# Message stages: inverse roots of the layer norms by Newton steps on VectorE, and moments of the first norm kept from the first stage

### Which function is being tuned?

```python
edge_index = jnp.stack([src, dst])
xn = _layernorm(x, axis=-1)
x = x + _L0_gnn_ref(xn, edge_index, ...) + _L0_mix_ref(xn[None], ...)[0]

# _L0_gnn_ref: 3 layers of graph attention over 125,000 edges and 6,250 loops
h = (x @ w).reshape(N, H, HD)
e = jax.nn.leaky_relu(s[src] + d[dst], negative_slope=0.2)
m = jax.ops.segment_max(e, dst, num_segments=N)
ex = jnp.exp(e - m[dst])
denom = jax.ops.segment_sum(ex, dst, num_segments=N)
alpha = ex / (denom[dst] + 1e-16)
out = jax.ops.segment_sum(h[src] * alpha[:, :, None], dst, num_segments=N)

# _L0_mix_ref: linear attention, two layer norms, a feed-forward of 1,024
k_phi, q_phi = _phi(k), _phi(q)
kv = jnp.einsum('blhd,blhe->bhde', k_phi, v)
k_sum = k_phi.sum(axis=1)
z = 1.0 / (jnp.einsum('blhd,bhd->blh', q_phi, k_sum) + 1e-06)
out = jnp.einsum('blhd,bhde,blh->blhe', q_phi, kv, z)
x = _layernorm(x + out, ln1_g, ln1_b)       # (x - mu) * rsqrt(var + 1e-5) * g + b
ff = jax.nn.relu(x @ W1 + b1) @ W2 + b2
x = _layernorm(x + ff, ln2_g, ln2_b)
```

### What does the change do?

The Sqrt on ScalarE and the reciprocal on VectorE are replaced by an initial guess from the bits of the variance (5 operations on VectorE) and three Newton steps (3 operations each). In `MixPairs` one such series serves both norms that are left there. `MixSums` writes mean and inverse root of the first norm into `moments`, a buffer that lasts for all three stages; `MixPairs` reads them there, and no longer works out statistics of its input. To make room, `zeros` becomes a view of `onehot`.

```diff
+class InverseRoot:
+
+
+    PER = 14
+    PARTS = ("guess", "step1", "step2", "step3")
+
+    def __init__(self, space, n):
+        self.v, self.half, self.root, self.t = (space.sb(f"root_{x}", [P, n]) for x in ("v", "half", "y", "t"))
+        self.bits = space.sb("root_bits", [P, n], I32)
+        self.count = Count(space.nc.vector, space.sem("root_dve"))
+
+    def enter(self, n):
+        self.count.base, self.count.n = n * self.PER - self.PER, 0
+
+    def part(self, nc, name, variance):
+
+        c, v, half, root, t, bits = self.count, self.v, self.half, self.root, self.t, self.bits
+        if name == "guess":
+            c.done(nc.vector.tensor_scalar(v[:, :], variance, LN_EPS, None, ALU.add))
+            c.done(nc.vector.tensor_scalar(half[:, :], v[:, :], -0.5, None, ALU.mult))
+            c.done(nc.vector.tensor_single_scalar(bits[:, :], v[:, :].bitcast(I32), 1, ALU.arith_shift_right))
+            c.done(nc.vector.tensor_copy(t[:, :], bits[:, :]))
+            c.done(nc.vector.tensor_scalar(root[:, :].bitcast(I32), t[:, :], -1.0, float(0x5F3759DF), ALU.mult, ALU.add))
+        else:
+            c.done(nc.vector.tensor_tensor(t[:, :], root[:, :], root[:, :], ALU.mult))
+            c.done(nc.vector.tensor_tensor(t[:, :], t[:, :], half[:, :], ALU.mult))
+            c.done(nc.vector.scalar_tensor_tensor(root[:, :], t[:, :], 1.5, root[:, :], ALU.add, ALU.mult))
...
-    DVE_AT = {0: "stats", 4: "add", 2: "aggr", 9: "scale", 19: "neg", 24: "phi"}
-    ACT_AT = {6: "root", 13: "turn", 19: "va0", 21: "exp", 23: "va1"}
+    DVE_AT = {0: "stats", 2: "aggr", 3: "guess", 4: "add", 5: "step1", 6: "step2", 7: "step3", 9: "scale", 19: "neg", 24: "phi"}
+    ACT_AT = {13: "turn", 19: "va0", 21: "exp", 23: "va1"}
...
+        elif name == "guess":
+            dve.wait_ge(self.s_mv, n)
+            self.inverse.enter(n)
+            self.inverse.part(nc, name, self.mv[:, :, 1])
+        elif name in InverseRoot.PARTS:
+            self.inverse.part(nc, name, None)
         elif name == "scale":
-            dve.wait_ge(self.s_std, n)
-            nc.vector.reciprocal(self.rstd[:, :], self.std[:, :]).then_inc(self.s_rstd, 1)
-            dve.wait_ge(self.s_rstd, n)
+            rstd = self.inverse.root
             for j in range(PAIR):
-                last = nc.vector.tensor_scalar(self.rest[:, 0, j, :], self.x[:, j, :], self.mv[:, j, 0:1], self.rstd[:, j:j + 1],
+                last = nc.vector.tensor_scalar(self.rest[:, 0, j, :], self.x[:, j, :], self.mv[:, j, 0:1], rstd[:, j:j + 1],
                                                ALU.subtract, ALU.mult)
             last.then_inc(self.s_xn, 1)
+            pair = bass.ds(it[0] * (2 * PAIR) + self.pair_no(it, t // WINDOW) * PAIR, PAIR)
+            nc.vector.tensor_copy(self.moments[:, 0, pair], self.mv[:, :, 0])
+            nc.vector.tensor_copy(self.moments[:, 1, pair], rstd[:, :])
...
-        if name == "root":
-            act.wait_ge(self.s_mv, n)
-            nc.scalar.activation(self.std[:, :], self.mv[:, :, 1], ACT.Sqrt, bias=keep["eps"][:, 0:1]).then_inc(self.s_std, 1)
-        elif name == "turn":
+        if name == "turn":
...
-    DVE_AT = {0: ["stats0"], 2: ["aggr0"], 11: ["scale0"], 19: ["neg"], 20: ["pos"], 22: ["phi"], 24: ["z"], 26: ["att"],
-              32: ["add2"], 33: ["stats2"], 34: ["aggr2"], 35: ["add1"], 36: ["stats1"], 37: ["aggr1"], 38: ["centre1"], 40: ["centre2"],
+    DVE_AT = {9: ["scale0"], 19: ["neg"], 20: ["pos"], 22: ["phi"], 24: ["z"], 26: ["att"],
+              32: ["add2"], 33: ["stats2"], 34: ["aggr2"], 35: ["add1"], 36: ["stats1"], 37: ["aggr1"], 38: ["centre1", "guess"], 39: ["step1"], 40: ["centre2"], 41: ["step2"], 42: ["step3"],
               44: ["finish1"], 46: ["finish2"], 48: ["total"]}
-    ACT_AT = {8: ["root0"], 15: ["turn"], 20: ["exp"], 30: ["att_turn"], 41: ["root1", "root2"], 48: ["y1_turn"],
+    ACT_AT = {15: ["turn"], 20: ["exp"], 30: ["att_turn"], 48: ["y1_turn"],
               50: ["relu0"], 52: ["relu1"], 55: ["relu2"], 1: ["relu3"]}
...
+        nc.vector.memset(self.mv[:, :, :, :], 1.0).then_inc(self.s_ones, 1)
+        dve.wait_ge(self.s_ones, 1)
...
-            if name == "stats0":
+            if name == "scale0":
                 dve.wait_ge(self.s_x, it[0] * 16 + (it[1] + 1) * 16)
-                self.statistics(0, self.x)
-            elif name == "aggr0":
-                self.aggregate(dve, 0, n)
-            elif name == "scale0":
-                self.invert(dve, 0, n)
-                dve.wait_ge(self.s_rstd[0], n)
                 for i in range(PAIR):
-                    last = nc.vector.tensor_scalar(self.xn[:, i, :], self.x[:, i, :], self.mv[0][:, i, 0:1], self.rstd[0][:, i:i + 1],
-                                                   ALU.subtract, ALU.mult)
+                    mean, rstd = (self.moments[:, j, bass.ds(it[0] * PAIR + ((self.first_pair + it[1]) * PAIR + i), 1)] for j in range(2))
+                    last = nc.vector.tensor_scalar(self.xn[:, i, :], self.x[:, i, :], mean, rstd, ALU.subtract, ALU.mult)
                 last.then_inc(self.s_xn, 1)
+            elif name == "guess":
+                if tags != "back":
+                    dve.wait_ge(self.s_mv[0], it[0] + (it[1] + 1))
+                if tags != "front":
+                    dve.wait_ge(self.s_mv[1], it[0] + it[1])
+                self.inverse.enter(it[0] + (it[1] + 1))
+                self.inverse.part(nc, name, self.mv[:, :, :, 1].rearrange("p j i -> p (j i)"))
+            elif name in InverseRoot.PARTS:
+                self.inverse.part(nc, name, None)
...
-                self.invert(dve, 1, n)
-                self.finish(dve, 1, n, self.y1, self.rows["ln1_b"]).then_inc(self.s_y1, 1)
+                self.finish(dve, 0, n, self.y1, self.rows["ln1_b"]).then_inc(self.s_y1, 1)
...
-                self.invert(dve, 2, n)
-                self.finish(dve, 2, n, self.y2, self.rows["ln2_b"]).then_inc(self.s_y2a, 1)
+                self.finish(dve, 1, n, self.y2, self.rows["ln2_b"]).then_inc(self.s_y2a, 1)
...
-    def invert(self, dve, j, n):
-        dve.wait_ge(self.s_std[j], n)
-        self.nc.vector.reciprocal(self.rstd[j][:, :], self.std[j][:, :]).then_inc(self.s_rstd[j], 1)
...
     def finish(self, dve, j, n, out, shift):
         dve.wait_ge(self.s_cen[j], n)
-        dve.wait_ge(self.s_rstd[j], n)
         for i in range(PAIR):
-            last = self.nc.vector.scalar_tensor_tensor(out[:, i, :], out[:, i, :], self.rstd[j][:, i:i + 1], shift[:, :], ALU.mult, ALU.add)
+            last = self.nc.vector.scalar_tensor_tensor(out[:, i, :], out[:, i, :], self.inverse.root[:, j * PAIR + i:j * PAIR + i + 1], shift[:, :], ALU.mult, ALU.add)
...
-            if name.startswith("root"):
-                j = int(name[4:])
-                act.wait_ge(self.s_mv[j], n)
-                nc.scalar.activation(self.std[j][:, :], self.mv[j][:, :, 1], ACT.Sqrt, bias=self.keep["eps"][:, 0:1]).then_inc(self.s_std[j], 1)
-            elif name == "turn":
+            if name == "turn":
...
-        zeros = sb("zeros", [P, GAT_SUM])
+        zeros = onehot[:, 0:3, :].rearrange("p k e -> p (k e)")[:, 0:GAT_SUM]
...
+            moments = space.sb("moments", [P, 2, N_TILES])
```

More of the change, by code:

```diff
@@ L1066, in pair_pe, with __init__ @@
         last.then_inc(self.s_sum, 1)
+class InverseRoot:
[19 more added lines that the diff above has]
+            c.done(nc.vector.scalar_tensor_tensor(root[:, :], t[:, :], 1.5, root[:, :], ALU.add, ALU.mult))
 class MixSums:
-    DVE_AT = {0: "stats", 4: "add", 2: "aggr", 9: "scale", 19: "neg", 24: "phi"}
-    ACT_AT = {6: "root", 13: "turn", 19: "va0", 21: "exp", 23: "va1"}
+    DVE_AT = {0: "stats", 2: "aggr", 3: "guess", 4: "add", 5: "step1", 6: "step2", 7: "step3", 9: "scale", 19: "neg", 24: "phi"}
+    ACT_AT = {13: "turn", 19: "va0", 21: "exp", 23: "va1"}
     PE_AT = {8: "turn0", 9: "turn1", 13: "k0", 14: "k1", 15: "v0", 16: "v1", 26: "kv0", 27: "kv1"}
-    def __init__(self, nc, space, io, dram, keep, cfg, kv_sum, ones):
+    def __init__(self, nc, space, io, dram, keep, cfg, kv_sum, moments, ones):
         sb, sem = space.sb, space.sem
-        self.nc, self.keep, self.kv_sum, self.ones = nc, keep, kv_sum, ones
+        self.nc, self.keep, self.kv_sum, self.moments, self.ones = nc, keep, kv_sum, moments, ones
+        self.inverse = InverseRoot(space, PAIR)
         self.wk, self.wv = sb("wk", [P, HALVES, D]), sb("wv", [P, HALVES, D])
@@ L1087, in __init__ @@
         self.stats, self.mv = sb("stats", [P, PAIR, 6]), sb("mv", [P, PAIR, 2])
-        self.std, self.rstd = sb("std", [P, PAIR]), sb("rstd", [P, PAIR])
         self.bank = [space.ps(f"side{i}", [P, 512]) for i in range(3)]
-        (self.s_w, self.s_x, self.s_stats, self.s_go, self.s_mv, self.s_std, self.s_rstd, self.s_xn, self.s_xt, self.s_xtc, self.s_k, self.s_v,
+        (self.s_w, self.s_x, self.s_stats, self.s_go, self.s_mv, self.s_xn, self.s_xt, self.s_xtc, self.s_k, self.s_v,
```

(53 more changed lines are left out.)

### Where does the old version spend its time?

The page is one execution under the profiler, slowest core; times in us unless marked ns, Lnnn a source line. Parts: engine busy times, 40 slices in busy tenths (PEclk is TensorE's granted clock), DMA queues, the critical chain, the costliest instruction groups (busy, mean ns, idle before and its releaser), DMA issues. The chain is left out here.

```text
span 7389.1 us, 97178 instructions
## 1 busy us (share of the span) xinstructions
PE 5320.2 (72%) x22394; PEld 3792.3 (51%) x22394; DVE 4943.2 (67%) x13271; ACT 4113.9 (56%) x13250; POOL 3955.3 (54%) x3916
## 2 busy tenths in 40 slices
PE   1758888743888887458888623999987787777578
PEld 1635555423555554435555313888873565555335
DVE  5556666675777777847777677667662587778673
ACT  4458888854889897459898752333335322111132
POOL 3277777746777775677777740000000577777322
PEclk7768888876989998669999866999998898888789
DMA  6244444425444443354444422000007534333302
GB/s 173 75 134 117 117 118 119 110 84 151 117 120 119 121 119 91 114 146 119 122 117 120 111 80 89 26 17 17 26 18 266 183 114 127 106 108 98 95 14 77
DMA packets 492152, 774.74 MB, mean 105 GB/s; under 512 B 86183, under 2 KB 367736, under 8 KB 491704
## 3 DMA queue, kind: packets, MB, share of 16 engines
q0 software_dynamic: 168240, 452.12, 22.4%
q1 hardware_dynamic: 323607, 319.65, 13.8%
HBM read 634.42 MB, written 146.27 MB: 106 GB/s over the span
## 5 line engine op out<-in xcount | busy, mean ns | idle before, releaser
L1681 POOL DMA_INDIRECT gm_got<-scratch_feat,keep_src_tab x2520 | 2533.1, 1005 | 785.0 <-issue 682.9
L1892 ACT ACTIVATE gm_got<-gm_got 128x64 f32<-128x64 f32 x10080 | 2453.8, 335 | 6.1 <-DVE gm_got L1815 6.1
L1940 PE MATMUL gm_bank<-gm_got,gm_onehot 128*128 128x264 f32 x5040 | 1803.0, 464 | 390.8 <-DVE gat_acc L1838 232.6
L1838 DVE TENSOR_TENSOR gat_acc<-gat_acc,gm_bank 128x264 f32 x2520 | 1073.0, 426 | 510.6 <-PE gm_bank L1940 237.3
L1940 PEld LDWEIGHTS gm_bank<-gm_got,gm_onehot 128*128 128x128 f32 x5040 | 942.1, 216 | 919.4 <-DVE gat_acc L1838 365.4
L1014 POOL DMA_INDIRECT mix1a_got<-scratch_rel_feat,layer_rel_tab x240 | 240.9, 1004 | 1390.7 <-issue 1389.5
L1014 POOL DMA_INDIRECT mix1b_got<-scratch_rel_feat,layer_rel_tab x600 | 613.0, 1022 | 190.4 <-issue 185.2
L1064 PE MATMUL mix1b_m_bank<-mix1b_got,mix1b_onehot 128*128 128x256 f32 x1200 | 387.0, 456 | 169.2 <-DVE layer_acc L1041 140.1
L1845 DVE TENSOR_TENSOR gm_onehot<-keep_iota_row,keep_dst_tab 128x896 f32<-128x896 f32 x360 | 389.7, 1082 | 28.2 <-PE gm_bank L1940 24.4
L1064 PEld LDWEIGHTS mix1b_m_bank<-mix1b_got,mix1b_onehot 128*128 128x128 f32 x1200 | 244.2, 222 | 281.1 <-DVE mix1b_onehot L1021 180.7
L3085 PE MATMUL moe_third<-moe_w_high,moe_cuts 128*128 128x256 f32 x1600 | 317.8, 291 | 29.4 <-DVE moe_xh L2971 29.4
(11 more groups left out here) (563 smaller groups left out, 11070.6 us busy)
## 6 DMA issues: line engine op xcount, KB each, us to landing
scratch_rel_feat<-rel_out SPq DMA_DIRECT2D x50, 1024.0 KB, 6.2
gm_got<-scratch_feat,keep_src_tab POOLq DMA_INDIRECT x2520, 2.8
gm_flags<-scratch_flags SPq DMA_DIRECT2D x90, 280.0 KB
gf_feat<-scratch_feat SPq DMA_DIRECT2D x75, 256.0 KB, 4.1
gf_old<-scratch_hidden SPq DMA_DIRECT2D x75, 256.0 KB, 4.5
scratch_hidden<-gf_h SPq DMA_DIRECT2D x75, 256.0 KB, 3.7
scratch_feat<-gf_row SPq DMA_DIRECT2D x50, 260.0 KB, 3.4
gm_x<-scratch_x SPq DMA_DIRECT2D x50, 256.0 KB
```

Source lines behind the costliest of these rows:

```text
L1681: nc.gpsimd.indirect_dma_start(out=got[:, place // GROUPS, place % GROUPS * GROUP + j, 0:GAT_ROW], out_offset=None, in_=dram["feat"][layer ...
L1838: nc.vector.tensor_tensor(a, a, bank[j % BANKS][:, 0:GAT_SUM], ALU.add).then_inc(s_acc, 1)
L1892: last = nc.scalar.activation(rows, rows, ACT.Copy, scale=got[:, b, i, D + h:D + h + 1])
L1940: nc.tensor.matmul(bank[i % BANKS][:, 0:GAT_SUM], onehot[:, i % HOTS, :], got[:, v[1] % B, i, :], start=True, stop=True).then_inc(s_sum, 1)
```

### How long did it take before?

| what | value |
|---|---|
| median time, 3 executions | 7402.55 us (7400.4 to 7408.89) |
| profiled execution: its time, span | 7390.92 us, 7389.1 us |
| busy over the span: PE, DVE, ACT, POOL | 72%, 67%, 56%, 54% |
| granted TensorE clock, mean | 0.85 |
| ACT Sqrt, 128x2 (L1463) | x75, mean 291 ns |
| DVE reciprocal, 128x2 (L1435), 1900 to 2900 us | x39, mean 151 ns |
| DVE statistics of an input tile (L1423), 1900 to 2900 us | x26, mean 415 ns |
| gathers of the message stages (L1681) | x2520; 1900 to 2900 us: 952/957/2080 ns shortest/median/longest |

### Did it help?

Slower: a run takes 0.58% more time than it did.

The kernel after takes 7444.06 us (median of 8 executions, 7435.54 to 7464.97) against 7402.25 us before: the ratio is 1.0058, with a 95% interval of 1.0047 to 1.0069. It is 42 us slower, beyond the range that was predicted.

What follows compares the result with a forecast made beforehand. GpSimd's issue of 2,520 gathers, 1.31 us each, was taken to bound the message stages, and no term acted on it. Only about 3 us of drain counted as gain, giving 7399 us, between 7380 and 7416.

Steps and rivals of the forecast that it cites:

- Step 1: Message stages: GpSimd issues row gathers 1.30 and 1.31 us apart without slack and sets the pace; VectorE waits 93.6 us for them.
- Step 2: ScalarE in the message stages: 221 us of table loads and square roots go, and the time saved becomes idle time.
- Step 3: Message stages: ScalarE saves 221 us, VectorE gains 133 us gross, neither counted; only about 3 us of drain counts.
- 133 us of new VectorE work in 50 visits: VectorE's pair visits: 14 operations at 0.19 us with the wait, gross, beside the path in an engine 66% to 73% busy.
- gain of 3 us from the drain behind the last gather: After the last gather: some 48 steps paced by ScalarE and VectorE shorten by about 3 us, mostly in the second stage.
- Step 4: Gathers: VectorE's new order stretches them, losing a tenth to a fifth of 126 us again, 7420 us; chance of slower 0.15.

### Why was the prediction wrong?

The forecast was no change: 7399 us, in a range of 7380 to 7416. The time is 7444.06 us, against 7402.25 us before (ratio 1.0058, 1.0047 to 1.0069).

**The main cause** is the Newton series itself. (A message stage has 30 windows; a window's softmax weights are worked out in parts A to E, of which A needs the window's gathers; the side work does one pair of node tiles in one window in the first stage and in two windows in the others, with one series a pair.) The series puts 14 dependent VectorE operations, 0.2 us apart, into an in-order queue that in two of three message stages had 1.9 us to spare behind the series' place, and in the first about none. With one Newton step for three (8 operations) the kernel took 7393.80 us, with three 7444.06, with each step done twice (23 operations) 7539.89. With Sqrt and reciprocal back and only the moments kept it took 7393.22 us. So the moments cost nothing, and the series costs all of it, by its last two steps.

**Step 1: "GpSimd runs flat out, and VectorE's operations are beside the path." This failed.** The reading was right as far as it went: each gather started 0.30 us after the one before had ended, and VectorE waited 93.6 us in 27 windows of the second stage for them. But each of those waits is also the measure of what VectorE may be late by. They came in turns of 5.0 and 1.9 us, the mean of 3.5 us hid this, and the series stands just ahead of the short one. In the second stage, from softmax part A to part E of a pair's second window, VectorE needs 15.8 us before, 17.6 with one step, 19.4 with three and 21.2 with six, and a window then takes 36.87, 36.72, 37.56 and 38.75 us (means of 20 windows of that stage). The first 1.8 us are free; the next 1.8 us cost 1.7 us a pair, and the 1.9 us beyond cost 2.4. With 3.5 us more from A to E and 1.9 us of room, 1.6 us a pair and 41 us in 25 pairs would be lost in these two stages, by estimate; 35 us were. After the change, part A waits for gathers in 14 windows of that stretch, where it was 27, and GpSimd waits up to 1.3 us for a freed slot. In the first stage part A had waited 5.1 us in all from 500 to 1400 us, so there was next to nothing to fill, and the series stands at steps 3 to 7, straight ahead of part A at step 8. Some room came from the table loads that had gone: with one step this stage took 1091.0 us, 1.2 us less than before, and part A waited 32.6 us; with three it took 1104.8 us, and part A waited 0.8 us. With the table loads put back beside the series, that stage grew from 1092.2 to 1153.0 us: 60.8 us in 25 windows, 2.4 us a window.

**Step 2: "the time that ScalarE saves becomes idle time." This is right in two stages and wrong in one.** With the Sqrt and its table loads back beside the series the kernel took 7498.29 us, 54 us more. In the second and third stages they made -0.9 and +3.9 us. There ScalarE waits for VectorE's part E after its load, and the saved time went into that wait: from 1900 to 2900 us it is 95.7 us with the loads and 167.0 us without, the longest 8.7 and 14.6 us. In the first stage they made 48.2 us: ScalarE comes from the value projection straight to the table load and the exponent, so about 1.9 of the 2.9 us saved a window shorten it. The measured loss is thus a net one: some 61 us lost and 48 us won in the first stage, 35 us lost in the others. The 48 us are what the loads cost on top of the three steps. Without the series they had cost little: with Sqrt and its loads in place of the series the first stage took 1096.4 us, and with one step and no loads 1091.0 us.

**Step 3: the terms.** The forecast's 133 us of new VectorE work in 50 visits was a fair size: 2.7 us a visit, and VectorE's piece between parts A and E grew by 3.5 us on average. It was set to nothing by an argument from a busy share of 66% to 73%, and this was the step that mattered. Nine more dependent operations a pair, added to the second and third stages of the kernel after, show how little the share says. Placed just ahead of a wait for gathers they made the median 7456.87 us, 13 us more; placed behind part E they made it 7488.14 us, 44 us more. In the profiled executions the two stages grew by 1 and 2 us in the one case and by 22 and 21 us in the other. The forecast's gain of 3 us from the drain behind the last gather is not seen.

**Step 4: the way to the other side.** The forecast named it as gathers stretched by VectorE's operations, 7420 us. The direction was right, the mechanism was not. The stretching did rise: the time of the gathers beyond 0.953 us each is 131.6 us before and 155.9 us after in the three stages, 48.9 and 61.0 us of it in the second. But with every step done twice it was smaller in the second stage than before the change (44.9 us) in a stage 54 us longer. And where a gather is stretched decides. In the kernel after, GpSimd waits for a freed slot in each pair of the second stage, some 34 us behind the part A that the series follows, and a gather stretched ahead of that wait only shortens the wait. Behind it, where part A waits for the last gather, the stretching is 1.74 us a pair after and 1.49 us before (means of 11 pairs, worked out from the traces): 0.25 of the 1.38 us by which a pair grew. The granted clock in that stage fell from 0.92 to 0.86 with the change (1950 to 2850 us), as TensorE spent longer at the lower level of 1.2 GHz: it falls there once a pair, in the pause in which TensorE waits for part A, and stays low for 20.5 us where it was 10 to 14 us before. It is also 0.86 with six steps and a kernel 96 us slower, 0.86 in both kernels with nine more operations a pair, and 0.84 before and after in the first stage (500 to 1400 us). So it does not make the differences between these. What part of the 48 us the lower clock makes by itself was not separated.

### What carries over to other kernels?

When one engine seems to run flat out, look for who waits for it and for how long each time. What may be added for nothing is the wait that comes next behind the place of the new work, not the engine's idle share and not the mean of the waits: here 1.8 us ahead of a wait of 1.9 us were free, and the next 1.8 us cost 1.7 us a pair. An operation that moves from ScalarE to an in-order VectorE costs a chain of small dependent instructions, so put such a chain just ahead of a known wait, and make it as short as the accuracy allows. A table load is worth removing where the next function's operand is ready already and nothing else holds the stage; where the engine waits for the operand anyway, removing the load wins nothing.

### What did the hardware show that was not expected?

- A change of function table cost 1.28 us and no more. In the kernel before, the load starts 0.018 us after the last activation ends, and where the operand is ready the next function starts 0.012 us after the load (medians of its 174 loads from 400 to 4120 us). The Trainium skill, page "ScalarE: Activation LUTs", section "What ACT_TABLE_LOAD costs", states about 1283 ns and about 1380 ns of drain on top; the trace agrees with the first figure and shows none of the second, and the measurement decides.
- A gather that GpSimd starts while VectorE builds a one-hot matrix from two tiles in SBUF (1.08 us) lasts until that operation's end and then 0.8 us more. In the kernel before, 233 gathers start within this operation with at least 0.15 us of it left; 229 of them end 0.80 to 0.84 us after it, and the longest takes 1.90 us in place of 0.96. The 661 gathers that start within an addition, which reads one operand from PSUM, take 0.94 to 0.97 us. The Trainium skill, page "SBUF — State Buffer", section "SBUF: two separate sides", describes a port pair that VectorE and GpSimd lock for a whole instruction, taken by VectorE with two SBUF inputs when GpSimd reads SBUF too; the gathers that start second behave so.
- In a chain of 128x4 VectorE operations, each waiting for the one before, starts are 0.20 us apart (median of the kernel after), with a median of 0.16 us of it busy. The 128x2 operations of the first stage are 0.20 us apart too, and 0.16 us busy: the price is that of an instruction, not of its columns.
